# A gated cross-attention and FFN block on one core: the first eight slots of every queue written out in a new order, with lent memory for odd pairs

## The chip, the cores and the metric

The kernel runs on one NeuronCore of a Trainium2 chip (trn2). A core has five engines that work through their own instruction queues: TensorE (PE, matrix products), VectorE (DVE), ScalarE (ACT), GpSimd (POOL) and SyncE (SP, which here only issues DMA transfers). They meet only at semaphores. The metric is the device time of one execution in microseconds (us), the median of the runs shown; a lower time is better.

## The reference

The block computes, for 64 batches of 64 tokens with 256 features, a cross-attention with 32 heads of 8 features and then a gated FFN with 1024 hidden features, each behind a tanh gate and a residual. All is float32.

```python
# x, ctx: (64, 64, 256); g_xattn, g_ffn: one number each
x = x + tanh(g_xattn) * attention(layernorm(x), ctx)
x = x + tanh(g_ffn) * ffn(layernorm(x))

def attention(x, context):
    q = x @ Wq.T; kv = concat([context @ Wk.T, context @ Wv.T])   # k and v interleaved
    q, k = rmsnorm(q), rmsnorm(k)                                   # per head, 8 features
    out = softmax(q @ k.T / sqrt(8)) @ v
def ffn(x):
    return (silu(x @ w_gate.T) * (x @ w_up.T)) @ w_down.T
```

## The kernel before, in words

**Pairs and slots.** Two batches make a pair (128 token rows, one per partition), so there are 32 pairs; four pairs make a group. The program is five queues, one per engine. Each queue runs the same loop over slots (`slots`, L103): slot i starts pair i, and in the same slot later stages of earlier pairs are worked on. `Step` (L48) names a pair, `s.back(n)` the pair n earlier. What an engine does in a slot, and in which order, is the function `emit` of that engine; slots 0 to 6 have an order of their own, `emit_filling`, since no FFN work exists yet (`FILL_PAIRS = 7`, L123). Whatever stands first in a queue is waited for first: nothing overtakes on an engine.

**One pair.** SP loads x and the context (`load_pair`, L275). DVE and POOL make the first layer norm: `first_stats`, `first_mean`, then on POOL `variance` (L860) and `rstd` (L865, a power), then `first_norm` (L659). PE transposes it and the context (`transposes`); ACT and DVE split the result into a high and a low float32r part (`t_hi` L519, `t_lo` L665), and every product is three matmuls, high by high, high by low and low by high (L326 to L328). `project` makes q and k ("qk"), then v. ACT squares q and k (L535), DVE sums them per head (`sums_of_squares` L670, `half_means` L675) and makes a first guess of the inverse root (`guess` L681). POOL refines the guess with three Newton rounds of four instructions each (`newton`, L873, L875, L877, L880). DVE multiplies q and k by it (`qk_norm`, L687). q is then split into float16 halves on DVE (`q_high` L697, `q_low` L702), k into float16 halves on ACT (`k_high` L548) and POOL (`k_low` L886, two instructions into the buffer `kz`). SP issues DMA transposes of both (`flip_q` L286, `flip_k` L294, two for k). PE makes the `scores` (L381) in two rounds, ACT the exponentials (`exps` L515), PE the weighted sums (`attend` L396) and transposes them back (`out_transposes` L406); DVE normalizes and adds the residual (`inverses` L707, `normalize` L712, `residual` L719), and a second layer norm follows (`second_stats`, `second_mean`, POOL `variance` and `rstd`, `second_norm` L733), whose result PE transposes (`y_transposes` L414) for the FFN (`y_hi` L539, `y_lo` L739).

**FFN.** Its products are cut into pieces, six a slot: gate, up and down products of a whole group, one group behind the attention. The first group's gate and up products begin in slot 7. `ffn_piece` issues one on PE; `ffn_event` of ACT and DVE and `h_rest` of POOL (L895) make the gated activation from it.

**Weights.** Eight pieces of weights come through a staging buffer of two halves; ACT makes the high part (`split_weights` L506), DVE the low part (L642). Two are for q, k and v, four for gate and up, two for down. Pieces 2 to 7 are split one a slot, in slots 0 to 5.

**Single buffers.** The guess `rqk`, `half_ms`, `qk32`, `q4`, `kz`, `qT` and `kT` exist once, so a pair overwrites what the pair before has left; in the fill the queue order of `emit_filling` and the semaphores both keep them apart.

Of the kernel before, what the change touches and what calls it, by code (L numbers as in the profile page):

```python
# [101 lines left out]

def slots(emit):  # L103

    for i in range(PAIRS + 2 * GROUP):
        group, q = divmod(i, GROUP)
        emit(Step(group // 2, group % 2, q))
# [8 lines left out]
FIRST = Step(0, 0, 0)  # L116


# [4 lines left out]
FILL_PAIRS = 7  # L123
AHEAD = 2
# [6 lines left out]
def feeding(s):  # L131
    return GROUP * s.grp + s.q >= GROUP + 3
# [8 lines left out]
def flamingo_block(nc, x, ctx_in, g_attn, g_ffn, w_qkv, w_up, w_down, out):  # L141
# [8 lines left out]
    with stack:  # L150
# [12 lines left out]
        ident16 = sb("ident16", [P, P], F16)  # L163
# [20 lines left out]
        kz_flat = sb("kz", [P, GRP_T * 2 * 2 * 2 * KROW], F16)  # L184
        kz = kz_flat[:, :].rearrange("p (g a u z c d) -> p g a u z c d", a=2, u=2, z=2, c=4, d=HD)
        qT = sb("qT", [P, GRP_T, 2, SEQ], F16)

        kT = sb("kT", [P, 2, GRP_T, 2, SEQ], F16)
# [11 lines left out]
        obuf = sb("obuf", [P, GROUP, DIM])  # L200

# [14 lines left out]
        def kz_rows(low, a):  # L216

            return kz[:, :, a, :, a, 2 * low:2 * low + 2, :]
# [6 lines left out]
        def ffn_bank(piece):  # L225
# [4 lines left out]
        names = """x_in0 x_in1 x_in2 x_in3 c_in0 c_in1 c_in2 c_in3 w_in0 w_in1 gate_in out_stored  # L230
            zeroed kz_zeroed ident_made const_made w_hi w_lo tanh_g gate_half
            bn1 mv1_done ve1_done rstd1_done xn_done tr_done tT_hi_done tT_lo_done qk_done v_done
            sq_done ss_done half_ms_done seeded newton nt1 nt2 nt3 norm_done hi_q hi_k lo_q lo_k qT_done kT_done
# [4 lines left out]
        x_in = [S[f"x_in{i}"] for i in range(4)]  # L238
        c_in = [S[f"c_in{i}"] for i in range(4)]
        w_in = [S[f"w_in{i}"] for i in range(2)]  # L240

# [15 lines left out]
        def split_in_slot(s):  # L257

            i = QKV_PIECES + s.pair()
            return [i] if i < len(pieces) else []  # L260

# [4 lines left out]
        def _(sp):  # L266
# [8 lines left out]
            def load_pair(s):  # L275
                pair = GROUP * s.half + s.q
                wait(sp, S["x1_done"], s.done(8))
                wait(sp, S["tr_done"], s.done(4))
                sp.dma_start(xbuf[:, s.ring(8), :], x_t[s.turn, pair, :, :]).then_inc(x_in[s.q], 16)
                sp.dma_start(cbuf[:, s.q, :], c_t[s.turn, pair, :, :]).then_inc(c_in[s.q], 16)  # L280

            def flip_q(s):

                wait(sp, S["s_done"], s.done(1, ROUNDS))
                sp.wait_ge(S["lo_q"], s.done())
                sp.dma_start(qT[:, :, :, :].rearrange("p g b n -> p g (b n)"), q4[:, :, :, :].rearrange("p h c d -> p (h c d)"),  # L286
                             transpose=True).then_inc(S["qT_done"], 16)

            def flip_k(s):

                sp.wait_ge(S["lo_k"], s.done())
                for b in range(2):
                    rows = slice(SEQ * b, SEQ * (b + 1))
                    sp.dma_start(kT[:, b, :, :, :].rearrange("p g a m -> p (g a) m"), kz_flat[rows, :],  # L294
                                 transpose=True).then_inc(S["kT_done"], 16)

            def emit(s):
                if s.pair() + AHEAD >= GROUP:
                    run(load_pair, s.back(-AHEAD))
                if QKV_PIECES <= s.pair() < len(pieces) - 2:  # L300
                    load_weights(s.pair() + 2)
                run(flip_q, s.back(2))
                run(flip_k, s.back(2))

            load_pair(Step(0, 0, 0))
            load_weights(0)
            load_weights(1)
            for q in range(1, GROUP):
                load_pair(Step(0, 0, q))
            for col, g in enumerate((g_attn, g_ffn)):  # L310
# [9 lines left out]
        def _(pe):  # L320
# [156 lines left out]
            def emit(s):  # L477
                if filling(s):
                    emit_filling(s)
                    return  # L480
# [475 lines left out]
```

## Time and profile before

| what | value |
|---|---|
| median of 3 runs | 508.37 us (508.11 to 508.69) |
| time of the profiled execution | 507.88 us |
| its span (first to last instruction) | 506.1 us |
| TensorE busy | 469.6 us, 93% of the span |
| VectorE, ScalarE, GpSimd busy | 347.2, 267.3, 306.7 us |
| TensorE's granted clock, mean | 0.959 of full speed |

The span leaves out 1.78 us that lie around it. Busy time counts an engine's own instructions; a matmul's end is modelled. The granted clock is that of the profile's rows, where 1.00 is 2.4 GHz and 0.50 is 1.2 GHz.

### The profile page before, as it was taken

The page shows a single profiled execution, that of the slowest core. Times are in us where ns is not written, and L with a number is a line of the kernel's source. Part 1 is how long each engine was busy: PE and PEld are TensorE (multiplying, and loading weights), DVE is VectorE, ACT ScalarE, POOL GpSimd, SP SyncE. Part 2 cuts the span into 40 slices and gives each one's busy share as a digit, 9 for nine tenths or more (in the row PEclk, how much of TensorE's full clock was granted, in tenths as well). Part 3 has the DMA queues.
Part 4 walks back from the last instruction along what each step waited for, and adds up shares of the span by engine and source line. Part 5 has one row for each costly group of instructions (what it writes and reads, how often), then busy time and mean ns, then how long its engine had stood idle before and what let it go on. Part 6 is the DMA issues. An engine that isn't in the chain of part 4 may idle for free.

```text
span 506.1 us, 13784 instructions
## 1 busy us (share of the span) xinstructions
PE 469.6 (93%) x5504; PEld 401.4 (79%) x5504; DVE 347.2 (69%) x783; ACT 267.3 (53%) x586; POOL 306.7 (61%) x649
## 2 busy tenths in 40 slices
PE   3487668998999999999999999999999999999997
PEld 3376546887988898888988898889988898869887
DVE  5657884788568866788578867787668867754441
ACT  4546653665456744666366644765456635651340
POOL 2676673777367774687467765678467755732340
PEclk9857886999999999999999999999999999999999
DMA  7278755454453336545463336345464335320101
GB/s 239 77 137 150 148 86 83 86 85 83 87 96 72 75 64 106 96 85 85 84 121 65 70 72 107 75 84 84 86 128 64 62 42 101 53 40 1 43 0 43
DMA packets 117136, 42.58 MB, mean 84 GB/s; under 512 B 102992, under 2 KB 116304, under 8 KB 117072
## 3 DMA queue, kind: packets, MB, share of 16 engines
q1 hardware_dynamic: 112800, 37.50, 42.0%
q10 hardware_dynamic: 4272, 4.20, 2.6%
q8 instruction: 44, 0.72, 0.6%
q14 instruction: 20, 0.16, 0.1%
HBM read 12.32 MB, written 4.19 MB: 33 GB/s over the span
## 4 chain that ended last, share of the span: by engine, by line
PE 74%; POOL 11%; DVE 8%; issue 3%; DMA 2%; ACT 1%; SPq 1%; POOLq 0%; ACTq 0%; DVEq 0%
PE bank L326 21%; PE bank L327 19%; PE bank L328 19%; PE bank L396 5%; PE bank L381 3%; PE bank L406 2%; POOL nt L873 2%; PE bank L414 2%; POOL rstd L865 2%; POOL nt L875 2%; POOL rqk L880 2%; POOL nt L877 1%; DVE qk L687 1%; POOL ve L860 1%; PE bank L340 1%
## 5 line engine op out<-in xcount | busy, mean ns | idle before, releaser
L895 POOL TENSOR_TENSOR h_lo<-hb,h_hi 128x512 fp32r<-128x512 f32 x64 | 82.5, 1290 | 52.1 <-ACT h_hi L569 52.1
L326 PE MATMUL bank<-yT_hi,wup_hi 128*128 128x512 f32 x256 | 105.8, 413 | 1.0 <-ACT yT_hi L539 1.0
L327 PE MATMUL bank<-yT_lo,wup_hi 128*128 128x512 f32 x256 | 101.8, 398 | 0.0
L328 PE MATMUL bank<-yT_hi,wup_lo 128*128 128x512 f32 x256 | 101.6, 397 | 0.0
L886 POOL TENSOR_TENSOR kz<-qk,kz 128x256 f16<-128x256 f32 x64 | 48.2, 772 | 58.0 <-ACT kz L548 58.0
L326 PE MATMUL bank<-wdn_hi,h_hi 128*128 128x256 f32 x256 | 74.3, 290 | 0.1
L515 ACT ACTIVATE p<-bank 128x512 f32<-128x512 f32 x128 | 69.1, 595 | 5.7 <-PE bank L381 5.7
L328 PE MATMUL bank<-wdn_hi,h_lo 128*128 128x256 f32 x256 | 72.1, 282 | 0.0
L327 PE MATMUL bank<-wdn_lo,h_hi 128*128 128x256 f32 x256 | 71.9, 281 | 0.0
L326 PE MATMUL bank<-wqkv_hi,tT_hi 128*128 128x256 f32 x192 | 60.1, 313 | 11.4 <-DVE tT_lo L665 10.4
L569 ACT ACTIVATE h_hi<-hb 128x512 fp32r<-128x512 f32 x64 | 40.2, 628 | 52.8 <-DVE hb L763 52.8
L758 DVE SCALAR_TENSOR_TENSOR hb<-hb,bank 128x512 f32<-128x512 f32 x64 | 43.2, 675 | 31.3 <-ACT hb L565 31.1
L565 ACT ACTIVATE hb<-bank 128x512 f32<-128x512 f32 x64 | 37.9, 592 | 45.6 <-PE bank L328 45.4
L326 PEld LDWEIGHTS bank<-yT_hi,wup_hi 128*128 128x128 f32 x256 | 48.4, 189 | 13.3 <-ACT yT_hi L539 1.4
L328 PEld LDWEIGHTS bank<-yT_hi,wup_lo 128*128 128x128 f32 x256 | 48.4, 189 | 11.8
L327 PE MATMUL bank<-wqkv_lo,tT_hi 128*128 128x256 f32 x192 | 56.7, 295 | 0.0
L328 PE MATMUL bank<-wqkv_hi,tT_lo 128*128 128x256 f32 x192 | 56.6, 295 | 0.0
L327 PEld LDWEIGHTS bank<-yT_lo,wup_hi 128*128 128x128 f32 x256 | 48.5, 189 | 9.0
L326 PEld LDWEIGHTS bank<-wqkv_hi,tT_hi 128*128 128x128 f32 x192 | 39.0, 203 | 14.6 <-issue 10.3
L326 PEld LDWEIGHTS bank<-wdn_hi,h_hi 128*128 128x128 f32 x256 | 48.4, 189 | 1.9 <-DVE hb L758 0.4
L763 DVE TENSOR_TENSOR hb<-hb,bank 128x512 f32<-128x512 f32 x64 | 43.9, 685 | 8.4 <-PE bank L328 4.1
L396 PE MATMUL bank<-p,vz 128*32 128x64 f32 x2048 | 45.3, 234 | 3.9 <-issue 2.6
(69 smaller groups left out, 957.1 us busy)
## 6 DMA issues: line engine op xcount, KB each, us to landing
xbuf<-x SPq DMA_DIRECT2D x32, 128.0 KB, 3.2
cbuf<-ctx_in SPq DMA_DIRECT2D x32, 128.0 KB, 2.4
out<-obuf ACTq DMA_DIRECT2D x7, 512.0 KB, 3.2
stage<-w_up SPq DMA_DIRECT2D x4, 512.0 KB, 4.1
kT<-kz SPq DMA_TRANSPOSE x64, 4.4
stage<-w_down SPq DMA_DIRECT2D x2, 512.0 KB, 3.9
stage<-w_qkv SPq DMA_DIRECT2D x2, 384.0 KB, 3.8
qT<-q SPq DMA_TRANSPOSE x32, 3.3
```

The lines of the kernel that those rows point to most:

```text
L326: mm(o, lh, rh, start=first, stop=False)
L327: mm(o, lh, rl, start=False, stop=False)
L328: return mm(o, ll, rh, start=False, stop=last)
L381: last = mm(o[:, tt, b, :], kT[rows, b, g, :, :].rearrange("p a m -> p (a m)"), qT[rows, g, b, :], start=True, stop=True)
L396: last = mm(o_ps[32 * j:32 * j + 32, col:col + SEQ], vz[:, s.ring(2), t, b, :, :].rearrange("p a c -> p (a c)"), p32[:, r, u, tt * P + b * ...
L515: nc.scalar.activation(p32[:, r, u, :], s_ps[u][:, :], ACT.Exp, scale=SCALE).then_inc(S["p_done"], 1)
L565: nc.scalar.activation(hb[:, c % 3, :], ffn_bank(piece)[:, :], ACT.Tanh, scale=0.5).then_inc(S["tanh_done"], 1)
L569: nc.scalar.activation(h_hi[:, c, :], hb[:, c % 3, :], ACT.Copy).then_inc(S["h_hi_done"], 1)
L758: v.scalar_tensor_tensor(out=buf, in0=buf, scalar=1.0, in1=ffn_bank(piece)[:, :], op0=ALU.add, op1=ALU.mult).then_inc(S["gt_done"], 1)
L763: v.tensor_tensor(buf, buf, ffn_bank(piece)[:, :], ALU.mult).then_inc(S["h_done"], 1)
L886: last = g.tensor_tensor(kz_rows(1, a), k32(a), kz_rows(0, a), ALU.subtract)
L895: g.tensor_tensor(h_lo[:, c, :], hb[:, c % 3, :], h_hi[:, c, :].bitcast(F32), ALU.subtract).then_inc(S["h_lo_done"], 1)
```

## The change

`slots` and SP's loop now begin at slot 8 (`WRITTEN = 8`). What the queues did in slots 0 to 7 is one function `fill` per engine that lists every call in turn, so that a stage's place no longer follows from a slot. `emit_filling`, `feeding` and the branches on them go, and with them a float16 identity matrix that was filled and never used. From slot 8 on each queue issues what it issued before, in the same order.

```diff
+def at(pair):
+    group, q = divmod(pair, GROUP)
+    return Step(group // 2, group % 2, q)
 def slots(emit):
-    for i in range(PAIRS + 2 * GROUP):
+    for i in range(WRITTEN, PAIRS + 2 * GROUP):
...
+def lends_kz(s):
+    return filling(s) and s.q % 2 == 1
+def lends_qkT(s):
+    return filling(s) and s.q % 2 == 1 and s.pair() < FILL_PAIRS - 2
...
+        kz_lent = obuf[:, :, :].rearrange("p j n -> p (j n)").bitcast(F16)
+        lent = hb[:, :, :].rearrange("p j n -> p (j n)").bitcast(F16)
+        kT_lent, qT_lent = lent[:, 0:2 * GRP_T * 2 * SEQ], lent[:, 2 * GRP_T * 2 * SEQ:3 * GRP_T * 2 * SEQ]
...
             def flip_q(s):
-                wait(sp, S["s_done"], s.done(1, ROUNDS))
+                wait(sp, S["s_done"], s.done(qkT_before(s), ROUNDS))
...
-            def flip_k(s):
+            def flip_k(s, b):
                 sp.wait_ge(S["lo_k"], s.done())
-                for b in range(2):
...
+                wait(sp, S["s_done"], s.done(qkT_before(s), ROUNDS))
...
             def guess(s):
+                if s.pair() < WRITTEN:
+                    wait(dve, S["norm_done"], s.done(1))
...
             def half_means(s):
+                if s.pair() < WRITTEN:
+                    wait(dve, S["newton"], s.done(1, NEWTON))
...
             def k_high(s):
-                wait(act, S["kT_done"], s.done(1, 32))
+                if s.pair() < 2:
+                    act.wait_ge(S["kz_zeroed"], s.pair() + 1)
+                wait(act, kT_done[(s.q - kz_before(s)) % 2], landed(s.back(kz_before(s)), 32))
...
+            def fill():
+                load_x(at(0))
+                load_weights(0)
...
```

In the fill, pairs 1, 3 and 5 keep k's halves in `obuf`, and pairs 1 and 3 keep the transposed q and k in `hb`; both are FFN buffers that are not in use yet. A pair's k halves then wait for the k transposes of the pair two before (`kz_before`), and a transpose waits for the scores of the pair two before (`qkT_before`). The two k transposes of a pair are two calls, and loads of x and of the context are two calls. Added waits (`norm_done` before a guess, `newton` before `half_means`, `lo_q` before `qk_norm`, `v_done` before `t_hi`, and two on the first layer norm) keep the single buffers apart now that the order does not.

POOL, from the end of pair 0's second Newton round to the start of pair 1's. Before, `variance` and `rstd` (`ve`, `rstd`) stand inside the Newton rounds, and `k_low` of pair 0 (`kz`) ahead of all rounds of pair 1:

```order
L860 TENSOR_TENSOR ve<-mv,eps 128x1 [waits mv1_done]
L865 TENSOR_TENSOR rstd<-ve,neg_half 128x1 [waits ve1_done]
L873 TENSOR_TENSOR nt<-half_ms,rqk 128x64 [waits newton]
L875 TENSOR_TENSOR nt<-nt,rqk 128x64 [waits nt1]
L877 TENSOR_TENSOR nt<-one_and_half,nt 128x64 [waits nt2]
L880 TENSOR_TENSOR rqk<-rqk,nt 128x64 [waits nt3]
L886 TENSOR_TENSOR kz<-qk,kz 128x8x2x16 [waits hi_k]
L886 TENSOR_TENSOR kz<-qk,kz 128x8x2x16
L873 TENSOR_TENSOR nt<-half_ms,rqk 128x64 [waits seeded]
```

The same place on POOL in the change, from pair 0's last round on:

```order
L1150 TENSOR_TENSOR nt<-half_ms,rqk 128x64 [waits newton]
L1152 TENSOR_TENSOR nt<-nt,rqk 128x64 [waits nt1]
L1154 TENSOR_TENSOR nt<-one_and_half,nt 128x64 [waits nt2]
L1157 TENSOR_TENSOR rqk<-rqk,nt 128x64 [waits nt3]
L1137 TENSOR_TENSOR ve<-mv,eps 128x1 [waits mv1_done]
L1142 TENSOR_TENSOR rstd<-ve,neg_half 128x1 [waits ve1_done]
L1150 TENSOR_TENSOR nt<-half_ms,rqk 128x64 [waits seeded]
L1152 TENSOR_TENSOR nt<-nt,rqk 128x64 [waits nt1]
L1154 TENSOR_TENSOR nt<-one_and_half,nt 128x64 [waits nt2]
L1157 TENSOR_TENSOR rqk<-rqk,nt 128x64 [waits nt3]
L1163 TENSOR_TENSOR kz<-qk,kz 128x8x2x16 [waits hi_k]
L1163 TENSOR_TENSOR kz<-qk,kz 128x8x2x16
```

`variance` and `rstd` moved out of the rounds to the place between two pairs, and `k_low` of pair 0 moved behind the first round of pair 1; for later pairs `k_low` stands between two pairs' rounds.

DVE, from pair 0's `qk_norm` (`qk`) to pair 1's guess (`rqk`), before:

```order
L687 TENSOR_TENSOR qk<-bank,rqk 128x512 [waits newton]
L697 CAST q<-qk 128x64x8 [waits norm_done]
L702 TENSOR_TENSOR q<-qk,q 128x64x8 [waits hi_q]
L670 TENSOR_REDUCE ss<-sq 128x64 [waits sq_done]
L675 TENSOR_SCALAR half_ms<-ss 128x64 [waits ss_done]
L681 TENSOR_SCALAR rqk<-half_ms 128x64 [waits half_ms_done]
L642 TENSOR_TENSOR wup_lo<-stage,wup_hi 128x1024 [waits w_hi]
```

The same in the change:

```order
L843 TENSOR_REDUCE ss<-sq 128x64 [waits sq_done]
L850 TENSOR_SCALAR half_ms<-ss 128x64 [waits ss_done,newton]
L866 TENSOR_TENSOR qk<-bank,rqk 128x512 [waits newton]
L858 TENSOR_SCALAR rqk<-half_ms 128x64 [waits half_ms_done,norm_done]
L876 CAST q<-qk 128x64x8 [waits norm_done]
L881 TENSOR_TENSOR q<-qk,q 128x64x8 [waits hi_q]
L838 TENSOR_TENSOR tT_lo<-bank,tT_hi 128x512 [waits tT_hi_done]
```

The sums of the next pair moved ahead of `qk_norm`, its guess moved right behind it, and the two splits of q moved behind the guess.

SP's queue in the change, for the flips of pairs 3 and 4 (pair 3's in lent memory, so `hb<-obuf`):

```order
L331 DMA_TRANSPOSE hb<-obuf 128x16x64 [waits s_done,lo_k]
L322 DMA_TRANSPOSE hb<-q 128x8x128 [waits lo_q,s_done]
L312 DMA cbuf<-ctx_in 128x256 [waits tr_done]
L331 DMA_TRANSPOSE hb<-obuf 128x16x64 [waits s_done,lo_k]
L322 DMA_TRANSPOSE qT<-q 128x8x128 [waits lo_q,s_done]
```

A q transpose and a context load now stand between the two k transposes of a pair; before, q's came first and both of k's followed it.

## Rows read from the trace of the kernel before

**Rows 1.** The page's first two lines: the span, and each engine's busy time.

```profile
span 506.1 us, 13784 instructions
PE 469.6 (93%) x5504; PEld 401.4 (79%) x5504; DVE 347.2 (69%) x783; ACT 267.3 (53%) x586; POOL 306.7 (61%) x649
```

**Rows 2.** Busy time by stage: stretch, length, PE, PEld, DVE, ACT, POOL, clock, DMA.

```profile
24.00:45.00 21.00, 16.34 (x206) 14.02 (x207) 13.35 (x31) 10.23 (x22) 14.54 (x36) 0.51 0.74 146
...
75.00:85.40 10.40, 7.71 (x97) 6.03 (x97) 4.36 (x14) 4.01 (x10) 4.71 (x15) 0.51 0.63 102
85.40:93.67 8.27, 8.27 (x82) 6.48 (x80) 6.99 (x13) 5.09 (x11) 3.49 (x6) 0.99 0.32 57
93.67:107.66 13.99, 13.99 (x162) 11.46 (x161) 11.34 (x26) 9.29 (x20) 10.73 (x22) 1.00 0.37 71
...
128.00:506.00 378.00, 374.49 (x4334) 322.44 (x4332) 257.57 (x581) 195.60 (x432) 225.58 (x459) 1.00 0.41 73
```

**Rows 3.** Timeline of POOL: start, length, instruction, idle before it and its releaser.

```profile
19.84 0.32 POOL L880 TENSOR_TENSOR rqk<-rqk,nt 128x64 f32<-128x64 f32 x1
21.72 1.50 POOL L886 TENSOR_TENSOR kz<-qk,kz 128x256 f16<-128x256 f32 x2 [1.56 <-ACT kz L548]
23.58 1.23 POOL L873 TENSOR_TENSOR nt<-half_ms,rqk 128x64 f32<-128x64 f32 x1 [0.36 <-DVE rqk L681]
...
27.50 0.19 POOL L860 TENSOR_TENSOR ve<-mv,eps 128x1 f32<-128x1 f32 x1
27.77 0.55 POOL L865 TENSOR_TENSOR rstd<-ve,neg_half 128x1 f32<-128x1 f32 x1
...
29.45 0.32 POOL L880 TENSOR_TENSOR rqk<-rqk,nt 128x64 f32<-128x64 f32 x1
...
71.65 0.32 POOL L880 TENSOR_TENSOR rqk<-rqk,nt 128x64 f32<-128x64 f32 x1
```

**Rows 4.** Timeline of DVE between the Newton rounds of pairs 1 and 2.

```profile
29.81 0.69 DVE L687 TENSOR_TENSOR qk<-bank,rqk 128x512 f32<-128x512 f32 x1 [1.03 <-POOL rqk L880]
30.53 0.43 DVE L697 CAST q<-qk 128x512 f16<-128x512 f32 x1
30.99 0.69 DVE L702 TENSOR_TENSOR q<-qk,q 128x512 f16<-128x512 f32 x1
31.60 0.68 DVE L670 TENSOR_REDUCE ss<-sq 128x64 f32<-128x512 f32 x1
32.32 0.57 DVE L675 TENSOR_SCALAR half_ms<-ss 128x64 f32<-128x64 f32 x1
32.92 0.20 DVE L681 TENSOR_SCALAR rqk<-half_ms 128x64 int32<-128x64 int32 x1
33.03 1.22 DVE L642 TENSOR_TENSOR wup_lo<-stage,wup_hi 128x1024 fp32r<-128x1024 f32 x1
```

**Rows 5.** Timeline of POOL: instructions that ran beside a DVE instruction, or without one.

```profile
33.20 1.23 POOL L873 TENSOR_TENSOR nt<-half_ms,rqk 128x64 f32<-128x64 f32 x1 [0.36 <-DVE rqk L681]
...
41.73 1.30 POOL L886 TENSOR_TENSOR kz<-qk,kz 128x256 f16<-128x256 f32 x2 [2.34 <-ACT kz L548]
...
76.19 0.52 POOL L877 TENSOR_TENSOR nt<-one_and_half,nt 128x64 f32<-128x64 f32 x1
```

**Rows 6.** Timeline of DVE: the residual beside the last row of group 5.

```profile
76.07 0.48 DVE L719 SCALAR_TENSOR_TENSOR xr<-asum,tgates,xbuf 128x256 f32<-128x256 f32 x1
```

**Rows 7.** Timeline of PE in slot 7, and the first row of slot 8.

```profile
80.31 0.77 PE L326 MATMUL bank<-yT_hi,wup_hi 128*128 128x512 f32 x1 [0.98 <-ACT yT_hi L539]
...
83.01 1.06 PE L406 MATMUL bank<-ident,oT 128*128 128x128 f32 x4
...
84.85 0.61 PE L381 MATMUL bank<-qT,kT 64*128 64x64 f16 x16
...
93.67 0.28 PE L326 MATMUL bank<-wqkv_hi,tT_hi 128*128 128x256 f32 x1
```

**Rows 8.** Waits of ACT from 14 to 94 us: total, times, longest.

```profile
ACT kz L548 <- DMA kT<-kz: 1.5, 2, 1.0
```

More of the change, by code:

```diff
@@ L113, in run @@
         work(pair, *more)
-FIRST = Step(0, 0, 0)
 def is_first(s):
@@ L123 @@
 FILL_PAIRS = 7
+WRITTEN = FILL_PAIRS + 1
 AHEAD = 2
@@ L297, in emit @@
             def emit(s):
[L298 to L301, printed above, removed]
+                run(load_x, s.back(-AHEAD))
+                run(load_c, s.back(-AHEAD))
                 run(flip_q, s.back(2))
[L303 to L307, printed above, removed]
@@ L308, in _ @@
-            for q in range(1, GROUP):
-                load_pair(Step(0, 0, q))
-            for col, g in enumerate((g_attn, g_ffn)):
-                sp.dma_start(gates[:, col:col + 1], g.partition_broadcast(P)).then_inc(S["gate_in"], 16)
-            load_weights(2)
-            load_weights(3)
-            for i in range(PAIRS + 2):
-                group, q = divmod(i, GROUP)
-                emit(Step(group // 2, group % 2, q))
+                run(flip_k, s.back(2), 0)
+                run(flip_k, s.back(2), 1)
@@ L319, in _ @@
+            fill()
+            for i in range(WRITTEN, PAIRS + 2):
+                emit(at(i))
         @block.tensor
@@ L497, in emit @@
                 ffn_piece(s.back(2), 5)
+            fill()
             slots(emit)
@@ L610, in emit @@
+            def emit(s):
+                run(squares, s.back(1))
                 run(take_oT, s.back(3))
@@ L623, in emit @@
                 ffn_event(s.back(2), 5)
-            run(t_hi, FIRST)
-            squash_gates()
-            act.wait_ge(S["zeroed"], 2)
-            act.wait_ge(S["kz_zeroed"], 1)
+            fill()
             slots(emit)
@@ L684, in qk_norm @@
             def qk_norm(s):
+                if s.pair() < WRITTEN:
+                    wait(dve, S["lo_q"], s.done(1))
                 dve.wait_ge(S["newton"], s.done(0, NEWTON))
@@ L777, in halve_gate @@
                 dve.wait_ge(S["gate_half"], 1)
-            def emit_filling(s):
-                run(first_stats, s.back(-1))
-                run(first_mean, s.back(-1))
-                run(second_norm, s.back(4))
-                if not is_first(s):
-                    run(t_lo, s)
-                run(y_lo, s.back(4))
-                run(first_norm, s.back(-1))
-                run(qk_norm, s.back(1))
-                run(q_high, s.back(1))
-                run(q_low, s.back(1))
-                run(sums_of_squares, s)
-                run(half_means, s)
-                run(guess, s)
-                run(inverses, s.back(3))
-                run(normalize, s.back(3))
-                run(residual, s.back(3))
-                run(second_stats, s.back(3))
-                run(second_mean, s.back(3))
-                split_more(s)
@@ L813, in emit @@
+            def emit(s):
+                run(first_stats, s)
+                run(first_mean, s)
+                run(sums_of_squares, s.back(1))
+                run(half_means, s.back(1))
+                run(guess, s.back(1))
+                run(first_norm, s)
                 run(y_lo, s.back(4))
@@ L819, in emit @@
                 ffn_event(s.back(2), 1)
-                if not feeding(s):
-                    run(second_stats, s.back(3))
-                    run(second_mean, s.back(3))
                 run(qk_norm, s.back(1))
@@ L833, in emit @@
                 ffn_event(s.back(2), 5)
-            run(first_stats, FIRST)
-            run(first_mean, FIRST)
-            run(first_norm, FIRST)
-            ones_and_zeros()
-            for i in range(QKV_PIECES):
-                split_weights(i)
-            run(t_lo, FIRST)
-            halve_gate()
+            fill()
             slots(emit)
@@ L925, in emit @@
                 h_rest(s.back(2), 5)
-            run(variance, FIRST, mv1, ve1, "1")
-            run(rstd, FIRST, ve1, rstd1, "1")
+            fill()
             slots(emit)
```

560 lines of the change are left out of this document (438 added, 122 removed).

## The prediction

> **What bounds the kernel now.** I read the stages first. From 93.67 us, where slot 8 begins on PE, PE is busy 13.99 of 13.99 us, and from 128 us to the end 374.49 of 378, at the full clock [rows 2]. PE sets the pace there, and the change leaves the queues from slot 8 on as they were. So the question is one number: when does PE reach the first matmul of slot 8, 93.67 us now [rows 7]? Each microsecond gained or lost before it should reach the end of the span as it is, unless slot 8 starts with an engine that lags. PE does the same work in all, 469.6 us busy by the page [rows 1]; what can be saved ahead of slot 8 is waiting and the low clock, for the granted clock was 0.51 from 24 to 45 us and from 75 to 85.4 us, with PE busy only 16.34 of 21.00 and 7.71 of 10.40 us [rows 2].
>
> Then I look at what paces the fill. The timeline of POOL shows a loop. Pair 0's Newton rounds end at 19.84 + 0.32 = 20.16 us, pair 1's at 29.77, pair 5's at 71.97 [rows 3]. That is 51.81 us for five pairs, 10.4 a pair. The loop closes through DVE: after the rounds come `qk_norm` (0.69), `q_high` (0.43), `q_low` (0.69), the next pair's sums (0.68), half means (0.57) and guess (0.20), from 29.81 to 33.12 [rows 4], and only then can POOL start the next rounds, at 33.20 [rows 5]. The rounds themselves, 23.58 to 29.77, hold two foreign things [rows 3]: a `variance` and `rstd` (0.8 us from 27.50 on), and a first instruction of 1.23 us where its like takes 0.32.
>
> That instruction tells a third thing to see. It ran 33.20 to 34.43 in the next pair, and DVE's low part of a weight piece ran 33.03 to 34.25 [rows 4, 5]: POOL's instruction ended 0.18 us after DVE's. A residual from 76.07 to 76.55 did the same to an instruction of the rounds, 0.52 us [rows 5, 6] for one whose usual length I take as 0.3. And `k_low` takes 1.30 us where DVE's `q_low` had ended before it [rows 5], 1.50 where it had not [rows 3]. So some DVE and POOL instructions that read SBUF don't run together. By these rows POOL loses about the DVE instruction's length less 0.26 (1.23 - 0.32 = 0.91 beside 1.22 less a late start; 0.52 - 0.30 = 0.22 beside 0.48), since its own front part overlaps.
>
> **The change, part by part.** The sum is made against the profiled execution's 507.88 us, which is 0.49 under the median of 508.37.
>
> *Start.* The context memory's, the attention buffer's zeros and the loads come in a new order: `vz` is now zeroed ahead of the first norm's output, and the second q/k/v weight piece is issued behind the context, both gates and another x. I estimate the first projection some 0.8 us later, and the first guess 0.4 later. But the first piece of gate and up weights, whose split stood beside pair 0's first Newton instruction, still falls into these rounds, so the end of pair 0's rounds stays at about 20.2 us. I take 0, with bounds of -1 (the split misses the rounds, 0.91 saved) and +1 (the late start counts in full).
>
> *The loop, pairs 1 to 5.* Out of the path between two pairs' rounds go `q_high`, `q_low` and the sums, and the half means no longer meet POOL. What stays is half means (0.20, the length of the like guess), `qk_norm` 0.69 and guess 0.20, with gaps 1.25 us instead of the 3.42 from 29.77 back-to-back to the next rounds, as from 20.16 to 23.58 [rows 3, 4]: -2.2. The first norm's `variance` and `rstd` leave the rounds and fit into that wait: -0.8. Into the path comes `k_low`, which used to run while DVE was busy: 1.30, and it waits for ACT's `k_high`, which can't begin before `qk_norm`, some 0.3 us after the guess is there: +1.6. `q_high` and `q_low` now run beside the rounds and hold POOL up by their length less 0.26 each: 0.17 + 0.43, +0.6. Together -0.8 a pair, five pairs: -4.0. Splits of weights stay beside POOL as before, and from pair 3 on the second norm's `variance` and `rstd` stay inside the rounds as before; both 0. Bounds: if the moved q splits and `k_low` were hidden altogether, -3.0 a pair, which POOL's own work allows only in part; if every DVE instruction that can stop POOL stops it for its whole length, q's two (1.12 instead of 0.60) and the two layer-norm outputs and the residual of about 0.4 to 0.5 each in the same way, about +0.7 a pair, +3.5 in all.
>
> *Lent memory.* It removes waits for a buffer. ACT waited for k's transposes before `k_high` 1.5 us in all, 2 times [rows 8], and neither wait was last for the rounds. I cost it at nothing by itself; it is what allows `k_low` to come early, and what the loop gains is counted above. SP's queue is at its limit next: a pair's transposes now have a context load and another pair's transpose between the two k halves, so pair 3's second half leaves late, by my count of SP's queue (an estimate) some 2 us after its data are ready. Inside slot 4 that is covered by PE's projections.
>
> *Slot 7.* Now: 71.97 to 80.31 us from pair 5's rounds to the first FFN matmul, 13.36 more to slot 8 [rows 3, 7]. The first stretch becomes a chain on ACT and PE: `qk_norm`, `k_high` of pair 5, then both exponentials of pair 4, its weighted sums, the transposes of pair 3 and their split, 7.5 us as I add the pieces, an estimate: -0.8. In the second, `out_transposes` and `transposes` (83.01 to 84.85, 1.8 us at the low clock [rows 7]) now stand ahead of the FFN, where PE waits anyway: -1.8. The first piece at the half clock cost 2.7 us (80.31 to 83.01 [rows 7]); with PE denser before it I take the full clock, half of it: -1.3. Against it stand the two splits of the down weights, 1.2 us each on DVE [rows 4], which are moved into this slot and stand in front of the gating of the second hidden block and of `t_lo` of pair 7; ACT has to make their high parts first. They keep PE from the sixth piece for about 1 us, and slot 8 starts with DVE about 0.7 us further behind: +0.9 with half of the second counted. Together -3.0.
>
> Sum: 0 - 4.0 - 3.0 = -7.0; 507.88 - 7.0 = 500.9, and with the 0.49 to the median **501.4 us**. Its own range is 498 to 505.
>
> *Rule against rows.* The rows say that POOL loses the part of a DVE instruction that it can't overlap, and I price that at length less 0.26. The Trainium skill, page "SBUF — State Buffer", section "Who interferes with whom", says that VectorE and GpSimd share a port pair, that an instruction with two SBUF inputs on VectorE contends with a GpSimd one that reads SBUF, and that the second to issue blocks fully. This speaks against the change, which moves q's split and more from POOL's waits into its rounds. By it the loop would lose the whole lengths, the +3.5 bound; by the rows -4.0. The trace agrees on the blocking (34.25 against 34.43) but not on a loss of the whole length.
>
> **Rivals.**
>
> (A) The forecast, 501.4. For it: the wait of 3.42 us is plain, and two thirds of it go.
>
> (B) A larger gain. The DVE instructions fall into POOL's remaining waits (for `k_high`, for the guess) more than beside the rounds, and the higher density of PE raises its clock in the stretch that was at 0.51 from 24 us on. Loop: 0.6 and half of 0.9 a pair less, about -1.0 times 5. 496.4, say 494 to 498. Against it: DVE has more to do in each pair's time than POOL has waits.
>
> (C) No gain: the rounds are stopped for whole lengths at each DVE instruction. The loop goes from -4.0 to about +3.5, a difference of 7.5: 508.9, say 506 to 510. Against it: 0.52 beside 0.48 us.
>
> (D) Slower, by PE's clock in slot 7. The stretch from 85.4 to 93.67 took 8.27 us at 0.99 [rows 2]. If the clock stays at 0.5 for all of the FFN pieces there, the stretch takes twice as long: 501.4 + 8.3 + 1.3 for the first piece = 511.0, say 509 to 513. It decides once slot 7 spends more than about 7 of its 11 us at the half clock. For it: the clock was 0.51 in two stretches in which PE worked three quarters of the time, and the order has waits for exponentials and for the moved splits in this slot. Against it: in the old order it rose in the same slot, after 5 us of work.
>
> That the change doesn't do what it says would be lent memory with nothing waiting for it: the 1.5 us above. That lies inside the range.
>
> **How the numbers follow.** A 0.60, B 0.18, C 0.12, D 0.10. The range that holds 8 in 10 takes A, the upper half of B and the lower part of C: 495.5 to 508.0. A measurement of this kernel tells 0.2%, 1.0 us, from no change: faster is under 507.4, slower over 509.4. A and B are faster, C is split (a quarter faster, half the same, a quarter slower), D is slower: faster 0.60 + 0.18 + 0.03 = 0.81, same 0.06, slower 0.13.
>
> **What would show it.** Right: pair 5's Newton rounds end at about 68 us (71.97 now), the period of a pair is about 9.6 us, the first FFN matmul comes at 75 to 77 us and slot 8 at about 86.5. The stretch from slot 8 to the end keeps its length of 412 us. In the rounds one would see instructions of 0.4 to 0.8 us beside q's split. Wrong: rounds that end at 72 or later (C), an FFN slot of 15 us or more at clock 0.5 (D), or a slot 8 whose first stretch has PE waits of over 1 us, so that the gain is given back after the fill.

## The result and the profile after

The changed kernel takes 502.09 us (median of 4 runs, 500.88 to 503.01) where the kernel before took 508.53 on the same chip (4 runs, 508.11 to 508.92). The ratio is 0.988 with a 95% interval of 0.9863 to 0.9898: faster by 1.2%, 0.7 us from the forecast and inside its own range. The parts of the sum did not all come out as forecast.

The first lines of the page of the changed kernel:

```profile
span 500.4 us, 13852 instructions
## 1 busy us (share of the span) xinstructions
PE 463.1 (93%) x5504; PEld 396.0 (79%) x5504; DVE 345.7 (69%) x784; ACT 265.9 (53%) x586; POOL 308.0 (62%) x647
```

The span is 5.7 us shorter [rows 1], but PE's idle time in it is not: 500.4 - 463.1 = 37.3 us, where it was 36.5. With as many matmuls as before, the page books the gain as 6.5 us less busy time, since fewer matmuls ran at the low clock (its mean is 0.979, where it was 0.959). An engine's idle total would have said that nothing was won.

Busy time of the changed kernel by stage (stretch, length, PE, PEld, DVE, ACT, POOL, PE's granted clock, DMA share, GB/s):

```profile
24.00:45.00 21.00, 15.02 (x240) 13.10 (x240) 14.19 (x33) 11.85 (x27) 16.58 (x39) 0.72 0.75 128
...
74.08:86.85 12.77, 10.64 (x101) 7.53 (x101) 9.22 (x16) 8.11 (x17) 7.59 (x14) 1.00 0.67 148
86.85:100.00 13.15, 12.52 (x153) 10.13 (x154) 10.54 (x26) 8.47 (x19) 8.80 (x19) 1.00 0.32 59
128.00:500.00 372.00, 368.80 (x4246) 316.86 (x4244) 254.40 (x572) 193.95 (x428) 223.50 (x454) 1.00 0.41 74
```

From 24 to 45 us the granted clock rose from 0.51 [rows 2] to 0.72, and POOL's busy time from 14.54 to 16.58 us. Slot 7 (the second line) ran at the full clock, with 2.13 us of waits that it did not have before. Slot 8, without a wait before [rows 2], now has 0.6.

The timeline of PE in the changed kernel, from the first FFN matmul on:

```profile
74.08 0.48 PE L402 MATMUL bank<-yT_hi,wup_hi 128*128 128x512 f32 x1
...
78.24 0.41 PE L459 MATMUL bank<-qT,kT 64*128 64x64 f16 x16 [1.12 <-DMA qT<-q]
...
84.58 0.50 PE L402 MATMUL bank<-yT_hi,wup_hi 128*128 128x512 f32 x1 [0.41 <-DVE hb L937]
...
86.85 0.36 PE L402 MATMUL bank<-wqkv_hi,tT_hi 128*128 128x256 f32 x1 [0.60 <-issue]
...
92.62 0.41 PE L413 MATMUL bank<-ident,xn 128*128 128x128 f32 x2 [0.63 <-DVE xn L832]
...
116.43 0.44 PE L492 MATMUL bank<-ident,yn 128*128 128x128 f32 x2 [1.05 <-DVE yn L912]
```

The first FFN matmul comes 6.23 us earlier than before, slot 8 6.82 us earlier [rows 7]. From slot 8 to the end it was 506.1 - 93.67 = 412.43 us and is 500.4 - 86.85 = 413.55: 1.1 us is given back. The last two lines show waits for DVE in it, but the kernel before also waits for `yn` in the slot of the last line:

```profile
121.65 0.44 PE L414 MATMUL bank<-ident,yn 128*128 128x128 f32 x2 [0.66 <-DVE yn L733]
```

In all, PE is idle for 6.14 us behind slot 8 where it was 5.55, and busy for 407.41 us where it was 406.88, so added waits are about half of the 1.1 us. That slot 8's date sets the time is shown by the runs below: in the ten kernels that keep this slot 7, or nearly so (the changed kernel among them), slot 8 begins between 83.97 and 99.20 us, and from there to the end it is 413.2 to 413.8 us in every one.

The gain was made in the loop of POOL. Its timeline, with the ends of pair 0's, 1's and 5's Newton rounds at 21.52, 28.92 and 66.99 us:

```profile
17.39 1.39 POOL L1150 TENSOR_TENSOR nt<-half_ms,rqk 128x64 f32<-128x64 f32 x1
18.86 0.32 POOL L1152 TENSOR_TENSOR nt<-nt,rqk 128x64 f32<-128x64 f32 x1
...
21.20 0.32 POOL L1157 TENSOR_TENSOR rqk<-rqk,nt 128x64 f32<-128x64 f32 x1
...
22.65 0.43 POOL L1150 TENSOR_TENSOR nt<-half_ms,rqk 128x64 f32<-128x64 f32 x1 [0.36 <-DVE rqk L858]
23.16 0.65 POOL L1152 TENSOR_TENSOR nt<-nt,rqk 128x64 f32<-128x64 f32 x1
...
24.54 1.35 POOL L1163 TENSOR_TENSOR kz<-qk,kz 128x256 f16<-128x256 f32 x2
...
28.60 0.32 POOL L1157 TENSOR_TENSOR rqk<-rqk,nt 128x64 f32<-128x64 f32 x1
...
32.64 0.32 POOL L1150 TENSOR_TENSOR nt<-half_ms,rqk 128x64 f32<-128x64 f32 x1
...
34.74 1.18 POOL L1150 TENSOR_TENSOR nt<-half_ms,rqk 128x64 f32<-128x64 f32 x1
...
40.28 1.35 POOL L1163 TENSOR_TENSOR kz<-qk,kz 128x256 f16<-128x256 f32 x2 [0.84 <-ACT kz L675]
...
66.67 0.32 POOL L1157 TENSOR_TENSOR rqk<-rqk,nt 128x64 f32<-128x64 f32 x1
```

From such lines of both kernels comes this table: the gap between the end of one pair's rounds and the first instruction of the next pair's, and the rounds' own length.

| pair | gap before | gap after | rounds before | rounds after |
|---|---|---|---|---|
| 1 | 3.42 | 1.13 | 6.19 | 6.27 |
| 2 | 3.43 | 3.72 | 6.20 | 6.02 |
| 3 | 3.76 | 3.40 | 7.32 | 5.79 |
| 4 | 3.43 | 3.03 | 7.32 | 5.20 |
| 5 | 3.43 | 4.41 | 7.31 | 6.50 |
| sum | 17.47 | 15.69 | 34.34 | 29.78 |

The five pairs take 45.47 us instead of 51.81. Of the 6.34 us, 1.78 come from the gaps and 4.56 from the rounds. The first gap, with `k_low` of pair 0 inside the rounds, is 2.29 us shorter; the other four, which hold `k_low`, are 0.51 us longer in sum. PE's higher clock is not what shortened this loop: before, DVE's sums followed `q_low` without a wait for PE or ACT [rows 4].

The timeline of DVE in the changed kernel shows what ran beside the long POOL instructions:

```profile
17.38 1.21 DVE L815 TENSOR_TENSOR wup_lo<-stage,wup_hi 128x1024 fp32r<-128x1024 f32 x1
18.76 0.91 DVE L954 MEMSET obuf<- 128x1024 uint32 x1 [0.16 <-issue]
...
22.94 0.69 DVE L881 TENSOR_TENSOR q<-qk,q 128x512 f16<-128x512 f32 x1
...
34.40 1.34 DVE L815 TENSOR_TENSOR wup_lo<-stage,wup_hi 128x1024 fp32r<-128x1024 f32 x1
...
40.29 0.81 DVE L832 TENSOR_SCALAR xn<-xbuf,mv,rstd 128x256 f32<-128x256 f32 x1
```

POOL's instruction of 1.39 us ended 0.19 us after DVE's split, that of 0.65 us 0.18 after `q_low`, that of 1.18 us 0.18 after a later split. POOL's instruction at 18.86 us, beside the memset, kept its 0.32 us.

### The profile page after: what moved, and what is told of

The parts are those of the page before. It is cut to its first block, busy times and chain, and to the rows that moved or that the text cites. A ratio compares the mean times of both kernels' runs of the same rounds, so it can differ in the third digit from the quotient of the medians.

```text
span 500.4 us, 13852 instructions
## 1 busy us (share of the span) xinstructions
PE 463.1 (93%) x5504; PEld 396.0 (79%) x5504; DVE 345.7 (69%) x784; ACT 265.9 (53%) x586; POOL 308.0 (62%) x647
## 4 chain that ended last, share of the span: by engine, by line
PE 73%; POOL 7%; DVE 6%; DMA 5%; issue 3%; SPq 2%; ACT 2%; POOLq 0%; DVEq 0%; ACTq 0%
PE bank L402 21%; PE bank L404 19%; PE bank L403 19%; PE bank L474 5%; PE bank L459 4%; PE bank L484 2%; DMA kT<-kz 2%; PE bank L492 2%; POOL nt L1150 2%; DMA xbuf<-x 1%; POOL rqk L1157 1%; SPq L331 1%; POOL nt L1152 1%; POOL nt L1154 1%; PE bank L416 1%
## 5 line engine op out<-in xcount | busy, mean ns | idle before, releaser
L1163 POOL TENSOR_TENSOR kz<-qk,kz 128x256 f16<-128x256 f32 x58 | 43.9, 776 | 44.0 <-ACT kz L675 44.0
L403 PEld LDWEIGHTS bank<-wdn_lo,h_hi 128*128 128x128 f32 x256 | 48.4, 189 | 0.0
```

The costliest lines, as they stand in the source:

```text
L403: mm(o, lh, rl, start=False, stop=False)
L1163: last = g.tensor_tensor(kz_rows(s, 1, a), k32(a), kz_rows(s, 0, a), ALU.subtract)
```

## The experiments

Each ratio is to the kernel before, timed beside the run; 502.1 us is the changed kernel.

**Both loans taken away.** The new order, with every pair in its own buffers.

```diff
 def lends_kz(s):
-    return filling(s) and s.q % 2 == 1
+    return False
 def lends_qkT(s):
-    return filling(s) and s.q % 2 == 1 and s.pair() < FILL_PAIRS - 2
+    return False
```

The distances `kz_before` and `qkT_before` become 1 throughout.

> The new order with no buffer lent: every pair uses the one kz, qT and kT, and waits for the pair just before it. Theory of the prediction (lending by itself is worth at most the 1.5 us that ACT waited for k's transposes before): 502 to 503.6 us. Rival (k_low now stands between two pairs' Newton rounds on POOL, so a late k_high counts in the loop): in the trace of the changed kernel k's transposes of pairs 0, 2 and 3 land about 1.9, 2.4 and 2.6 us after the moment at which the next pair's k_high runs, so 504 to 509 us, with idle time of POOL before k_low growing by 2 to 7 us in the fill.

Measured: 514.27 us, ratio 1.0123 (1.0103 to 1.0143): slower than the kernel before, and over both of my ranges. Waits from 14 to 95 us, the engines' and then the DMA queue's (total, times, longest):

```profile
POOL kz L1163 <- ACT kz L675: 19.7, 6, 5.1
ACT kz L675 <- DMA kT<-kz: 14.0, 4, 4.4
```

```profile
SPq L158 <- PE bank L459: 18.3, 4, 5.7
...
SPq L322 <- PE bank L459: 6.2, 1, 6.2
```

ACT's `k_high` waits for the transposes of the pair before, POOL's `k_low` for `k_high`, and with `k_low` the next Newton rounds. SP's transposes wait for scores. The loans are what permits this order: without them the change would have cost 6 us.

**The loans alone, in the old order.** Both loans as in the change, while all queues issue the old sequence of the fill.

> The old order of slots 0 to 7 with the lent buffers and the waits of the change. Theory (the order makes the gain): 507 to 508.7 us, the 1.5 us of waits for k's transposes gone and little else. Rival (lent memory makes most of the gain): 503 to 505 us. Pair 5's Newton rounds end near 71 us by the theory, near 68 by the rival.

Measured: 508.7 us (12 runs), ratio 1.0015 (1.0003 to 1.0026). The loans alone gain nothing. So neither half is worth anything by itself, and the 1.5 us of waits [rows 8] were no measure of the loans. My reading is that they were short because the old order had been drawn up around the single buffers.

**One loan at a time.** First k's halves alone (`lends_qkT` is False).

> The new order with k's halves lent to odd pairs, but one qT and one kT for all: a transpose waits for the scores of the pair just before. Without any lending the time was 514.3 us and ACT's k_high waited 14.0 us for k's transposes in the fill. Theory (that wait, which stands in POOL's loop, is the whole loss): k_high waits for no transpose, 502 to 504 us. Rival (transposes that wait for scores make the loss, 18.3 us of SP waiting for PE's scores there against 5.0 in the changed kernel): 508 to 513 us, with PE waiting for kT.

Measured: 508.6 us (12 runs), ratio 1.0009 (0.9994 to 1.0023), within the rival's range: PE waited 11.8 us for `kT` from 14 to 95 us. Then the transposed q and k alone (`lends_kz` is False).

> The new order, with only the memory for transposed q and k lent to odd pairs; k's halves have one buffer again. Without any lending the new order ran at 514.3 us, with k's halves lent alone at 508.6 us, with both at 502.1 us. Theory (the two loans work on different waits, k's halves on the k_low and k_high that wait for the last transpose of the pair before, the transposed q and k on the transposes that wait for the scores, and either wait is enough to hold the order back): 506 to 511 us, and ScalarE's k_high waits again for a DMA transpose, SyncE hardly for scores. Rival (the loan of transposed q and k is what counts and that of k's halves adds little once scores no longer hold the queue): 502 to 504 us. Rival 2 (one buffer of k's halves costs all of it): 513 to 515 us.

Measured: 505.74 us (5 runs), ratio 0.995 (0.9937 to 0.9962). The DMA queue's waits of the first of the two, and the engines' of the second:

```profile
SPq L158 <- PE bank L459: 13.7, 4, 4.6
```

```profile
POOL kz L1163 <- ACT kz L675: 13.4, 6, 3.1
...
ACT kz L675 <- DMA kT<-kz: 4.1, 2, 2.6
...
ACT kz L675 <- DMA hb<-kz: 2.9, 1, 2.9
```

In the changed kernel POOL's waits for `k_high` are 4.9 us and 2.9 us for the two buffers, and the queue waits 5.0 us for scores. So each loan removes its own wait: k's halves 514.27 - 508.6 = 5.7 us, the transposed q and k 514.27 - 505.74 = 8.5, both 12.2, which is 2.0 less than the sum. Neither wait alone holds the order back fully, as my theory for the second run had it; its 505.74 lies between theory and rival.

**q's splits moved back.** `q_high` and `q_low` of pairs 0 to 6 stand right behind `qk_norm`, in the gap.

```diff
                 qk_norm(at(0))
+                q_high(at(0))
+                q_low(at(0))
                 guess(at(1))
-                q_high(at(0))
-                q_low(at(0))
```

> The changed kernel with q_high and q_low of each fill pair put back right behind qk_norm, ahead of the next pair's guess. Theory (the q splits cost 1.1 us a pair in the path between rounds, and 0.5 to 0.6 beside them): about +0.5 us a pair, +2 to +3 in all, 504 to 505 us, with normal lengths of the Newton instructions that ran 0.4 to 0.8 us. Rival (earlier q makes earlier transposes and scores, and that is what limits): 501 us or less.

Measured: 502.21 us (6 runs), ratio 0.9893 (0.9873 to 0.9913), no difference from the change in time, so neither range was met. The loop on POOL does differ, in the end of pair 0's rounds, the start of pair 1's and the end of pair 5's:

```profile
20.34 0.32 POOL L1157 TENSOR_TENSOR rqk<-rqk,nt 128x64 f32<-128x64 f32 x1
...
22.86 0.32 POOL L1150 TENSOR_TENSOR nt<-half_ms,rqk 128x64 f32<-128x64 f32 x1 [1.43 <-DVE rqk L858]
...
67.51 0.32 POOL L1157 TENSOR_TENSOR rqk<-rqk,nt 128x64 f32<-128x64 f32 x1
```

The first gap is 2.20 us instead of 1.13, longer by about the two splits (0.43 and 0.69 us). Over five pairs the gaps are 18.30 us instead of 15.69 and the rounds 28.87 instead of 29.78: the loop is 1.70 us longer. In this profile that is hidden by a start that was 0.86 us earlier (20.66 for 21.52 us) and by 0.66 us less between the loop and slot 8. With starts that vary so (see below), the time alone can't show a term of this size.

**DVE's weight splits replaced by memsets.** The low parts of the four gate and up pieces are set to zero, so that the products with them contribute nothing.

```diff
             def split_weights(i):
+                if QKV_PIECES <= i < UP_PIECES:
+                    v.memset(pieces[i][2].bitcast(F32), 0.0).then_inc(S["w_lo"], 1)
+                    return
```

> The low parts of the four gate and up weight pieces are set to zero by a memset on DVE in place of the subtraction, so the products with these low parts add nothing. A memset reads no SBUF. Theory (DVE's subtraction stops POOL): POOL's instructions beside it lose nothing, 1.07, 0.6, 0.86 and 0.9 us in the trace of the changed kernel, so the rounds of pair 5 end about 3 us earlier, near 64 us, and the time is 499 to 500. Rival (the loop is held elsewhere, or the memset stops POOL as well): 501.5 to 502.5 us.

Measured: 499.92 us (4 runs), ratio 0.9841 (0.9819 to 0.9863), about 2 us under the change, with an interval that just touches the change's. POOL's rounds of pair 0 beside the first memset (17.73 to 18.64 us on DVE):

```profile
17.90 0.29 POOL L1157 TENSOR_TENSOR nt<-one_and_half,nt 128x64 f32<-128x64 f32 x1
18.27 0.32 POOL L1160 TENSOR_TENSOR rqk<-rqk,nt 128x64 f32<-128x64 f32 x1
```

They have their usual length. The rounds of pairs 0 to 5 are 2.87 us shorter in sum than in the change (1.07 of it at pair 0), and pair 5's end at 64.48 us, as the theory has it. So the stopping of POOL by DVE's subtraction still costs the changed kernel up to 2 us; a memset is also 0.3 us shorter than the subtraction, so not all of the 2 us is the stopping.

**The start.** The loads of the q, k and v weights ahead of the context tiles, the gate's constants and `vz`'s zeros later.

```diff
                 load_x(at(0))
                 load_weights(0)
                 load_c(at(0))
-                load_gate(0)
-                load_gate(1)
-                load_x(at(1))
                 load_weights(1)
-                load_x(at(3))
+                load_x(at(1))
+                load_x(at(2))
...
```

> The changed kernel with another start: the second q/k/v weight piece and the x of pair 2 are issued earlier, the gates later, vz is zeroed behind the first norm's output, and the gates' tanh stands behind the first squares. In the changed kernel pair 0's Newton rounds end at 21.52 us, 1.36 later than before the change. Theory (the loop on POOL paces the fill from its first round on): pair 0's rounds end 1 to 1.5 us earlier and the time falls by as much, 500.5 to 501.2 us. Rival (scores of pair 0 wait for its transposes and for ACT's weight split, which don't move): 501.8 to 502.5.

Measured: 502.01 us (5 runs), ratio 0.9874 (0.9855 to 0.9893), no difference. The trace shows why, in DVE's timeline: `first_stats` of pair 3 stood ahead of pair 0's sums and waited there for its tile.

```profile
14.52 0.43 DVE L821 BATCH_NORM_STATS2 st<-xbuf 128x6 f32<-128x256 f32 x1 [2.60 <-DMA xbuf<-x]
14.86 0.67 DVE L843 TENSOR_REDUCE ss<-sq 128x64 f32<-128x512 f32 x1
```

So it was run again with one call more moved:

```diff
-                first_stats(at(3))
                 sums_of_squares(at(0))
                 half_means(at(0))
                 guess(at(0))
                 ones()
+                first_stats(at(3))
```

> The changed kernel with the start of the earlier experiment (weights asked for ahead of the context tiles, gate constants later) and with the statistics of pair 3's tile moved on VectorE from ahead of pair 0's sums of squares to behind its first guess, since they waited 2.6 us there for their tile. Theory (the start's wait is in the path): the guess of pair 0 comes 1.2 us earlier, its rounds end at 20 to 20.6 us, and the kernel takes 500.5 to 501.2 us. Rival (what the start gains is lost again before the FFN, since later pairs are paced by VectorE and GpSimd and pair 0 is one of seven): 501.7 to 502.5 us, with the rounds of pair 5 ending where they did.

Measured: 501.04 us (4 runs), ratio 0.9857 (0.9843 to 0.987).

```profile
13.48 0.69 DVE L843 TENSOR_REDUCE ss<-sq 128x64 f32<-128x512 f32 x1 [1.55 <-ACT sq L660]
14.20 0.20 DVE L850 TENSOR_SCALAR half_ms<-ss 128x64 f32<-128x64 f32 x1
```

The sums come 1.4 us earlier than in the run before. In this profile pair 0's rounds end at 20.39 us, 1.13 earlier than in the change, pair 5's 0.67, the first FFN matmul 1.09 and slot 8 1.47 earlier, and the medians differ by 1.05. That fits the theory, but does not show it: in six other runs with the change's own start (both loans away, each loan alone, q's splits, slot 7, PE kept busy) pair 0's rounds end at 20.35 to 20.83 us, so most of the 1.13 us is that the change's own profile was a late one, and the intervals of the two kernels touch (0.9843 to 0.987 and 0.9863 to 0.9898).

**Slot 7.** q's last split and its transpose of pair 5 ahead of its k, and the two down-weight splits behind the sixth FFN event of slots 7 and 8.

```diff
-                split_weights(6)
...
-                split_weights(7)
...
                 ffn_event(at(5), 5)
+                split_weights(6)
```

> The changed kernel with slot 7 relieved: q of pair 5 is split in a gap of DVE and flipped ahead of its k, and the splits of the two down weight pieces stand behind the FFN events of slots 7 and 8. In the changed kernel PE waits in slot 7 for pair 5's transposes (1.12 us) and for DVE behind the splits (0.41 and 0.60 us), and slot 8 has further waits of about 1 us. Theory (these waits are the missing part of what I forecast for slot 7): 500 to 500.8 us. Rival (the splits only move the wait into slots 8 to 10, where DVE has 11 us of work in 14): 501.8 to 503.

Measured: 504.2 us (6 runs), ratio 0.9926 (0.9908 to 0.9944), 2.1 us slower. Its slot 7, from 72.56 us on, is 0.94 us shorter, with PE's wait for q's transpose gone, but PE's timeline behind it has new waits:

```profile
90.79 0.41 PE L413 MATMUL bank<-ident,xn 128*128 128x128 f32 x2 [1.35 <-DVE xn L833]
...
107.22 0.41 PE L413 MATMUL bank<-ident,xn 128*128 128x128 f32 x2 [1.88 <-DVE xn L833]
...
117.06 0.44 PE L492 MATMUL bank<-ident,yn 128*128 128x128 f32 x2 [1.38 <-DVE yn L913]
```

DVE's queue shows where they come from. Each moved split waits there for ACT's high part, which ACT makes at the end of its own slot, and holds up what stands behind it:

```profile
86.94 1.46 DVE L816 TENSOR_TENSOR wdn_lo<-stage,wdn_hi 128x1024 fp32r<-128x1024 f32 x1 [1.65 <-ACT wdn_hi L631]
...
103.69 1.48 DVE L816 TENSOR_TENSOR wdn_lo<-stage,wdn_hi 128x1024 fp32r<-128x1024 f32 x1 [1.65 <-ACT wdn_hi L631]
```

That is some 3.1 us of DVE's time a slot (1.65 of waiting, 1.46 of work), ahead of the `xn` that PE waits for. So the splits moved the wait into slots 8 and 9, as the rival says, at more than its price. What q's earlier transpose is worth by itself was not run. Together with the first edit of the start:

> Both edits of e5_start and e6_slot7. If they are terms of one sum, the gains add: 498.5 to 499.8 us. If the one hides the other (PE's FFN can't begin before the y of pair 3, which ACT's order sets), no better than the better of the two.

Measured: 505.29 us (8 runs), ratio 0.9953 (0.9936 to 0.9971). Nothing is added; as the first edit of the start won nothing either, this says little on whether gains add.

**PE kept busy in the early slots.** Matmuls into an unused result buffer, 24 ahead of pair 2's projection, 16 ahead of pair 0's scores and 20 ahead of pair 2's.

```diff
+            def warm(n):
+                for _ in range(n):
+                    mm(ffn_ps[1][:, 0:DIM], wqkv_hi[:, 0, 0:P], wqkv_hi[:, 0, 0:DIM], start=True, stop=True)
...
+                warm(24)
                 project(at(2), "qk")
```

> The changed kernel with 24, 16 and 20 matmuls of 128 by 256 that nobody reads put on TensorE ahead of the projection of pair 2, the scores of pair 0 and those of pair 2, into a result buffer that stands empty until the FFN; they raise TensorE's load in the early slots, where its granted clock was below 0.75. Theory (in the first six slots the order of VectorE, GpSimd and ScalarE sets the pace, and TensorE's clock there costs nothing that reaches the end): within 0.5 us of 502.1, with a higher granted clock in the stretch from 14 to 45 us and the rounds of pair 5 ending where they did. Rival (the low clock of the early slots is part of the path): 1 to 3 us faster, 499 to 501 us. Rival 2 (the added matmuls stand in the way of the projections): 503 to 505 us.

Measured: 501.05 us (4 runs), ratio 0.9861 (0.9846 to 0.9876). PE's timeline with the added matmuls, and the first and last matmul of the q, k and v projections of pair 2 behind them:

```profile
21.61 3.76 PE L546 MATMUL bank<-wqkv_hi 128*128 128x256 f32 x24
25.21 0.28 PE L402 MATMUL bank<-wqkv_hi,tT_hi 128*128 128x256 f32 x1
...
27.20 0.28 PE L404 MATMUL bank<-wqkv_hi,tT_lo 128*128 128x256 f32 x1
```

and the same projection in the changed kernel:

```profile
24.41 0.55 PE L402 MATMUL bank<-wqkv_hi,tT_hi 128*128 128x256 f32 x1 [4.37 <-DVE tT_lo L838]
...
28.17 0.41 PE L404 MATMUL bank<-wqkv_hi,tT_lo 128*128 128x256 f32 x1
```

18 matmuls took 2.27 us instead of 4.17, at a granted clock of 1.00 over these 2.27 us and of 0.50 over the 4.17. The clock from 24 to 45 us is 0.84 instead of 0.72, and 1.00 instead of 0.91 from 45 to 65. Pairs 1 to 5 take 37.16 us from the end of pair 1's rounds to pair 5's, where the change takes 38.07. The stretches from there to the first FFN matmul and on to slot 8 are 0.4 us shorter each, but they are as short in the run with pair 3's statistics moved (6.67 and 12.39 us, here 6.67 and 12.37), which has no added matmuls. My theory, that the clock in the fill costs nothing that reaches the end, does not hold up: the medians say about 1 us, just beside the rival's range, though the intervals of this run and the change touch.

**Both together.** The start with pair 3's statistics moved, and the added matmuls.

> The two edits that took about 1 us each off the changed kernel, together: the start with pair 3's statistics behind the first guess (501.0 us alone) and the added matmuls of the early slots (501.0 us alone). Theory (they act on different waits, the one on the first tile's way to pair 0's guess, the other on the length of projections and scores later): the gains add, 499.6 to 500.4 us, pair 0's rounds ending below 20.5 us and the first FFN matmul at 71.3 to 72.3 us. Rival (both only bring forward the same point, and what stands behind it, DMA transposes of pair 5 and ScalarE's work in slot 7, takes it back): 500.8 to 501.3 us.

Measured: 499.54 us (5 runs), ratio 0.9833 (0.9811 to 0.9854), the fastest kernel of this study that computes the whole reference.

```profile
71.70 0.47 PE L402 MATMUL bank<-yT_hi,wup_hi 128*128 128x512 f32 x1
...
83.97 0.35 PE L402 MATMUL bank<-wqkv_hi,tT_hi 128*128 128x256 f32 x1 [0.60 <-issue]
```

The first FFN matmul and slot 8 come 2.4 and 2.9 us before those of the change. That is 2.55 us under the change, where the two gains of 1.05 and 1.04 us give 2.09, so they fit a sum. For each alone the interval still touches that of the change (0.9863 to 0.9898); for both together it does not, and only that is shown. Pairs 1 to 5 take 37.15 us from the end of pair 1's rounds to pair 5's, as in the run before (37.16).

## Why the prediction was right, and where its sum was wrong

| term | forecast | measured |
|---|---|---|
| start, to the end of pair 0's rounds | 0 | +1.36 |
| loop, pairs 1 to 5 | -4.0 | -6.34 |
| slot 7, to the first FFN matmul | -0.8 | -1.25 |
| slot 7, from there to slot 8 | -2.2 | -0.59 |
| slot 8 to the end | 0 | +1.1 |
| sum | -7.0 | -5.7 |

The rows hold for the two profiles. That the sum came within 0.7 us of the time is in part luck: the loop and the first part of slot 7 gave 2.8 us more than forecast, and the start, the rest of slot 7 and the stretch behind it took 4.1 us back.

- **What bounds the kernel: right.** The date of slot 8 decided, and the stretch behind it kept its length but for 1.1 us. My sign against me, waits of over 1 us in slot 8's first stretch, was not reached: 0.63 us there and 1.05 two slots on, of which the old order had 0.66. I had counted half of DVE's lag, 0.35 us, in slot 7's term and nothing behind it.
- **The start: 0 is near what most runs show, not what this profile shows.** The first projection came 1.89 us later (10.74 us for 8.85) and the first guess 1.86 (15.55 for 13.69), where I had estimated 0.8 and 0.4; the rounds of pair 0 gave 0.49 back (5.70 us for 6.19). The first weight piece did fall into the rounds, as forecast, 1.07 us longer for one instruction. But in six other runs with this start pair 0's rounds ended at 20.35 to 20.83 us, only 0.2 to 0.7 later than before the change, and the old order with loans had 20.73.
- **The loop: more than forecast, and from other parts.** I gave -3.0 of the -4.0 to the gaps and -1.0 to the rounds. It was -1.78 and -4.56. In the gaps the saving of 2.2 us was right: the one gap without `k_low` fell by 2.29, and q's splits put back made it 1.07 longer. The term that was too small is `k_low` in the path, +1.6. With it I expected gaps of 3.42 - 2.2 + 1.6 = 2.82 us; the four that hold it took 3.03 to 4.41, 3.64 on the mean, 2.5 more than the one without. The rows show two reasons. `k_low` itself took 1.90 us in the gap ahead of pair 2, beside DVE's work. And behind `k_low` of pair 2 (40.28 us) the guess came late, since half means took 0.66 us beside it, where I had put 0.20. The step that failed in the rounds is "Splits of weights stay beside POOL as before, and from pair 3 on the second norm's `variance` and `rstd` stay inside the rounds as before; both 0". Before, a weight split stood beside each of the five pairs' rounds; after, only beside those of pairs 2 and 5, and pair 4's rounds hold no `variance` at all (5.20 us for 7.32). I had read the order of the first pairs and carried it to the later ones.
- **Lent memory: priced in the wrong order.** I costed it at nothing by itself, from waits of the old order. In the old order that is right (508.7 us); in the new one the loans are worth 12.2 us, and the order without them loses 6. That `k_low` can come early only with them, as I wrote, holds.
- **Slot 7: the work went, waits came.** At 1.00 of the clock and with two stages moved ahead, PE's busy time fell by 2.7 us (13.36 to 10.64), close to the 3.1 forecast. I allowed 0.9 for the splits of down weights and nothing for the transposes of pair 5, which PE waits for 1.12 us.
- **Rule against rows.** The Trainium skill, page "SBUF — State Buffer", section "Who interferes with whom", has the second to issue block fully. The rows of after agree: three POOL instructions ended 0.18 to 0.19 us after DVE's that began before them. What POOL loses is so what is left of DVE's instruction when POOL's begins, less about 0.14 us: 0.33 of 0.47 us beside `q_low`, 1.07 of 1.20 beside a split. My length less 0.26 gives 0.43 and 0.95, and I had read the rule as a loss of DVE's whole length, which it does not say. Rival C rests on that reading and fell: what q's splits now cost the rounds is less than what the weight splits and `variance` and `rstd` that left them had cost. (Its own sum is low, too: -0.8 + 0.52 and three times 0.4 to 0.5 make +0.9 to +1.2 a pair, not +0.7.)
- **The other rivals.** B (loop -9, 496.4) is half borne out: the loop came between A's -4.0 and its -9, though from what left the rounds, and not from DVE's work hidden in POOL's waits. The higher clock that it names came, 0.72 for 0.51; the run with added matmuls puts about 1 us on what was still missing of it. D fell: slot 7 ran at the full clock.

What stays open: how much of the 1.36 us of the start is the order and how much the landing of its loads, which moved the end of pair 0's rounds by up to 1.2 us between profiles of one order. And the parts of the rounds' gain were read from the lengths of the rows; only the weight splits were tested, by the memsets.

## What to carry to other kernels

A short wait in the old order is no price for the buffer that it stands for: an order grows around its buffers, so a second buffer and a new order are to be priced together, and the one without the other can cost more than both bring. In a loop paced by one engine, list gap and length for every pair rather than for one, for what stands beside it differs from pair to pair. And what is gained ahead of a dense stretch is kept only as far as every engine arrives there early: the moved splits in slot 7 won 0.9 us and lost 3 behind it, where DVE stood waiting for ACT.

## What was not expected of the hardware

- The blocking goes both ways. Beside POOL's `k_low` (40.28 us) DVE's layer-norm output took 0.81 us where its like took 0.41, and half means behind it 0.66 for 0.20: that one ended 0.05 us after `k_low`'s second instruction.
- DVE's memset, 0.91 us over 128 x 1024, left the POOL instructions beside it at 0.29 and 0.32 us, while the subtraction of the same shape stopped one for 1.07 us.
- 24 matmuls that nobody reads ahead of a projection brought it to the full clock: 1.00 granted and 2.27 us for its 18 matmuls, instead of 0.50 and 4.17. The kernel with these and 36 more took about 1 us less, by its median. In the changed kernel PE had stood idle for 4.37 us ahead of that projection.
